# A decoder layer in float32 on one core: the last units of the first attention take the scores of four heads in one block instead of two blocks of a pair

## The chip, the cores and the metric

The program runs on one core of a Trainium2 chip. The metric is the device time of one execution in microseconds (us). Three timed runs of the kernel before are given, and one profiled execution, from which all rows below are read. TensorE is called PE, VectorE DVE, ScalarE ACT, GpSimd POOL; the engines run their own instruction streams in order and meet through semaphores.

## The reference, cut to what matters

A decoder layer on `x` of 2 sequences of 512 tokens, width 1024: a first causal self-attention, a second attention with its own reads and writes of the state, and a gated feed-forward part of inner width 2752; after each of the three, the sum with its input is normalised. The change touches the first part alone:

```python
def _L0_attn_ref(x, Wq, bq, Wk, bk, Wv, bv, Wo, bo):
    h, hd = (32, 32)
    q = (x @ Wq.T + bq).reshape(b, l, h, hd).transpose(0, 2, 1, 3)
    k = (x @ Wk.T + bk).reshape(b, l, h, hd).transpose(0, 2, 1, 3)
    v = (x @ Wv.T + bv).reshape(b, l, h, hd).transpose(0, 2, 1, 3)
    scores = jnp.einsum('bhqd,bhkd->bhqk', q, k) / math.sqrt(hd)
    scores = jnp.where(causal, scores, -jnp.inf)
    att = jax.nn.softmax(scores, axis=-1)
    out = jnp.einsum('bhqk,bhkd->bhqd', att, v)
    return out.transpose(0, 2, 1, 3).reshape(b, l, d) @ Wo.T + bo
```

## The kernel before, in words

The first attention (`self_attention`) has 32 heads of 32 columns. It goes over 8 groups of 4 heads, and in each group over 8 units: a unit is one block of 128 queries of one sequence, so units 0 to 3 see 128, 256, 384 and 512 keys, and units 4 to 7 the same again for the second sequence. For a unit `s` the stages are:

1. Scores (`score_products`, L189): three terms (q and k are each split into an upper and a lower part), each one matmul per head. A head occupies 32 rows of PE, head `j` the rows from `32*j`. The first term of head `j` waits until the exponential of the same head of unit `s-1` is done, since the scores of all units use one buffer `sa_S`.
2. Peaks (`extrema`, L250, on DVE): mask and extremum of each head's scores, one custom instruction per head and a short read of its accumulator. It gives the shift for the exponential.
3. Exponentials (L240, on ACT), one instruction per head with the row sums, and a reciprocal of the sums on DVE for each pair of heads (`inverses`, L309).
4. Normalising (`fused_norm`, L357, on POOL), in place, one instruction per head, released to PE by pairs.
5. Turning (`turn_pair`, L206, on PE): the probabilities of each head are transposed into `sa_T`, which has room for two heads, and lifted out of it (`lift`, L231): heads 0, 1 and 2 by DVE, head 3 by ACT. The turning of head 0 waits until head 2 of the unit before was lifted, that of head 2 until head 0 was lifted.
6. Value products (`value_products`, L219, on PE), whose result ACT copies out (L297) and DVE subtracts for the lower part (L338).

`fused_tensor`, `fused_scalar` and `fused_vector` write these stages out as a pipeline: in step `s` the scores of unit `s` are taken, unit `s-1` is turned (`T_LAG`), and unit `s-2` has its value products (`PV_LAG`). Between the parts of a step PE does pieces of the projections of the next group's q, k and v (`beside`, L667), in an order fixed by a plan of 16 steps that runs 10 steps ahead of the units. In the last group there is no next group, so from its unit 3 on, `(16 - 10) // 2`, no projection stands beside the units. In those five units, called alone, the order differs: on PE

```python
        for pair in range(2):
            if alone:
                score_products(pe, A, Q, g, s, PAIRS[pair])
            ...
            if late:
                turn_pair(pe, A, C, gt, u, pair)
```

and on DVE the peaks of heads 2 and 3 come after the lifts of heads 0 and 1 of the unit before and after the reciprocals of the first pair (L324 to L330). Units that are not alone have all four heads' scores in one block on PE, and all four peaks ahead of the lifts on DVE. After unit 7 of the last group two steps without scores empty the pipeline, and a barrier ends the phase; the next phase (`cross_read`) begins with loads from DRAM.

Of the kernel before, what the change touches and what calls it, by code (L numbers as in the profile page):

```python
# [24 lines left out]
UNITS = BATCH * QB  # L25
# [232 lines left out]
def fused_tensor(pe, A, Q, before, C, g, ended=False, alone_from=UNITS, beside=nothing, inputs_ready=nothing,  # L258
                 values_ready=nothing):

    for s in range(PV_LAG if ended else UNITS):
        late = None if ended and s >= T_LAG else behind(g, s, T_LAG)
        alone = not ended and s >= alone_from
        if not ended:
            inputs_ready(g, s)
            if not alone:
                score_products(pe, A, Q, g, s, range(H4))
# [3 lines that stand above are left out]
            beside(2 * s + pair)  # L271
            if late:
                gt, u = late
                pe.wait_ge(A.probs_ready, gt * 2 * UNITS + 2 * u + pair + 1)
                turn_pair(pe, A, C, gt, u, pair)
            if pair == 0 and (at := behind(g, s, PV_LAG)):
                values_ready(*at)
                go, u = at
                since(pe, A.out_hi, go, UNITS, u)
                since(pe, A.out_lo, go, UNITS, u)  # L280
                value_products(pe, A, A.O[:, 0:P], go, u, Q.v if s >= PV_LAG else before.v)
# [235 lines left out]
def projection_plan():  # L517

    plan = []
    for half in range(2):
        for k in range(3):
            n = 3 * half + k
            pieces = PIECES[n]
            plan += [("product", n, piece, pieces) for piece in range(pieces)]
            if k == 0:
                plan.append(("turn", half, 0, 1))
    return plan


PLAN = projection_plan()
LEAD = len(PLAN) // 2 + 2
# [6 lines left out]
def self_attention(nc, mem, sem, C, X, scratch, rope):  # L540
# [4 lines left out]
    with ExitStack() as ctx:  # L545
# [35 lines left out]
        def staged(m, half):  # L581

            at = half if m == 2 else m
            return vt[:, at * SEQ:(at + 1) * SEQ]

        def has_next(g, more):

            return not isinstance(g, int) or g + more <= LAST

        def ahead(g, step):  # L590

            at = step + LEAD
            return (g, at) if at < len(PLAN) else (g + 1, at - len(PLAN))

        with nc.Block() as block:
# [58 lines left out]
            @block.tensor  # L654
            def _(pe):
                def product(p, n, piece, pieces):

                    m, half = OF_PRODUCT[n % 3], n // 3
                    at = slice(half * SEQ, (half + 1) * SEQ)
                    if piece == 0 and half == 0:  # L660
                        pe.wait_ge(w_split, 3 * p + n + 1)
                    terms = [(w, x, c) for c in range(KC) for w, x in ((wh, xh), (wl, xh), (wh, xl))]
                    for k in range(piece * len(terms) // pieces, (piece + 1) * len(terms) // pieces):
                        w, x, c = terms[k]
                        if isinstance(p, int) and p == 0 and n == 0 and k % 3 == 0:
                            pe.wait_ge(x_lo, c + 1)
                        last = pe.matmul(bank[:, :], w[:, m, c, :], x[:, c, at], start=(k == 0),  # L667
                                         stop=(k == len(terms) - 1), skip_group_check=True)
                    if piece == pieces - 1:
                        last.then_inc(proj_ready, 1)  # L670

                def drained(p, n, turns):

                    if n or not isinstance(p, int) or p:
                        pe.wait_ge(proj_out, 6 * p + n)
                    if turns or not isinstance(p, int) or p:
                        pe.wait_ge(v_ready, 2 * p + turns)

                def beside(p, step):
                    if not has_next(p, 0):  # L680
                        return
                    kind, n, piece, pieces = PLAN[step]
                    if kind == "product":
                        if piece == 0:
                            drained(p, n, n // 3 + (n % 3 > 0))
                        product(p, n, piece, pieces)
                    else:
                        pe.wait_ge(proj_out, 6 * p + 3 * n + 1)
                        for k in range(QB):
                            t = QB * n + k  # L690
                            last = pe.transpose(bank[:, k * P:(k + 1) * P], vt[:, t * P:(t + 1) * P], C.ident[:, :])
                        last.then_inc(v_turned, 1)

                def inputs_ready(g, u):

                    if u % QB == 0:
                        b = u // QB
                        pe.wait_ge(proj_hi, 4 * g + 2 * (b + 1))
                        pe.wait_ge(proj_lo, 4 * g + 2 * (b + 1))

                def values_ready(g, u):
                    if u % QB == 0:
                        pe.wait_ge(v_ready, 2 * g + u // QB + 1)

                def group(g, r):
                    fused_tensor(pe, A, sets[r], sets[1 - r], C, g,
                                 alone_from=UNITS if has_next(g, 1) else (len(PLAN) - LEAD) // 2,
                                 beside=lambda step: beside(*ahead(g, step)),
                                     inputs_ready=inputs_ready, values_ready=values_ready)

                for step in range(LEAD):
                    beside(0, step)
                over_groups(pe, SELF_GROUPS, group)
                fused_tensor(pe, A, sets[0], sets[1], C, SELF_GROUPS, ended=True, values_ready=values_ready)

# [61 lines left out]
            @block.vector  # L777
            def _(dve):
                for c in range(KC):
                    dve.wait_ge(x_hi, c + 1)  # L780
                    dve.tensor_tensor(xl[:, c, :], xraw[c], xh[:, c, :].bitcast(F32),  # L781
                                      ALU.subtract).then_inc(x_lo, 1)

                def beside(p, r, step, wanted):

                    if not has_next(p, 0) or PLAN[step][0] != wanted:
                        return
                    kind, n, piece, pieces = PLAN[step]
                    Q = sets[r]
                    if kind == "product" and piece == pieces - 1 and n % 3:  # L790
                        m, half = OF_PRODUCT[n % 3], n // 3
                        at = slice(half * SEQ, (half + 1) * SEQ)
                        hi, lo = ((Q.qh, Q.ql), (Q.kh, Q.kl))[m]
                        dve.wait_ge(proj_hi, 4 * p + 2 * half + n % 3)
                        dve.tensor_tensor(lo[:, at], staged(m, half), hi[:, at].bitcast(F32),
                                          ALU.subtract).then_inc(proj_lo, 1)
                    if kind == "turn":
                        dve.wait_ge(v_turned, 2 * p + n + 1)
                        dve.tensor_copy(Q.v[:, QB * n:QB * (n + 1), :],
                                        bank[:, :].rearrange("p (c n) -> p c n", c=QB)).then_inc(v_ready, 1)  # L800

                def out_free(g, r):
                    dve.wait_ge(stored_lo[r], 8 * (g - r) + 16)

                def group(g, r):
                    def aside(step, wanted):
                        p, at = ahead(g, step)
                        beside(p, r if step + LEAD < len(PLAN) else 1 - r, at, wanted)

                    fused_vector(dve, A, C, g, r, scale, oh, ol, out_free,  # L810
                                 alone_from=UNITS if has_next(g, 1) else (len(PLAN) - LEAD) // 2, beside=aside)

                for step in range(LEAD):
                    beside(0, 0, step, PLAN[step][0])
                    if PLAN[step][0] == "turn":
                        rope_angles(dve, rope, pos_loaded, rope_order, rope_reduced)
                over_groups(dve, SELF_GROUPS, group)
                fused_vector(dve, A, C, SELF_GROUPS, 0, scale, oh, ol, out_free, ended=True)

# [1501 lines left out]
```

## Time and profile before

| | |
|---|---|
| three timed runs, median (lowest to highest) | 1700.84 us (1699.94 to 1708.0) |
| the profiled execution, its own time | 1704.4 us |
| its span, first to last instruction | 1702.6 us |
| mean granted clock of PE, as a share of full speed | 0.918 |
| PE busy | 1470.7 us (86%) |
| DVE busy | 1034.7 us (61%) |
| ACT busy | 657.7 us (39%) |
| POOL busy | 391.2 us (23%) |
| the stretch of the alone units, first scores of unit 3 to the start of the next phase's work | 465.9 to 512.9 us of the span |

Busy time is averaged over phases with different limits. What the change is worth is read from the stretch of the alone units, at 465.9 us and later.

### The profile page before, as it was taken

What the parts mean: (1) busy time and instruction counts of PE and PEld (TensorE: products, weight loads), DVE (VectorE), ACT (ScalarE), POOL (GpSimd) and SP (SyncE); (2) the same over time, 40 slices, a digit from 0 to 9 for tenths busy, and PEclk for the clock granted to TensorE, in tenths of its full rate; (3) what the DMA queues carried; (4) which work ended last, traced back from release to release, by engine and by line L of the source; (5) the groups of instructions that cost most, each with busy time, mean ns of one, the idle gap of its engine ahead of it and who ended that gap; (6) DMA issues with size and microseconds to landing.
All of it is one profiled execution on the core that took longest, in us unless ns stands there. A gap on an engine that the chain in (4) does not pass through costs nothing. (4 is left out here: it accounts for less than half of the span.)

```text
span 1702.6 us, 26002 instructions
## 1 busy us (share of the span) xinstructions
PE 1470.7 (86%) x8930; PEld 1118.1 (66%) x8930; DVE 1034.7 (61%) x2252; ACT 657.7 (39%) x1560; POOL 391.2 (23%) x511
## 2 busy tenths in 40 slices
PE   6999999999975989558867879738999999999994
PEld 4777777777753877435544656516777777777773
DVE  4555555555553466348848577566776666666667
ACT  4555556455531111136635565524222222222212
POOL 2453555445331444213310100100000000000004
PEclk9999999999956999569987989868999999999997
DMA  4110111010007553231235201014221221222107
GB/s 173 38 63 2 64 65 51 14 63 26 26 22 235 180 160 129 75 124 64 76 116 181 50 26 25 25 49 149 76 73 57 68 72 57 69 74 74 62 2 198
DMA packets 72988, 134.05 MB, mean 79 GB/s; under 512 B 7318, under 2 KB 46248, under 8 KB 72104
## 3 DMA queue, kind: packets, MB, share of 16 engines
q1 hardware_dynamic: 71144, 124.15, 21.9%
q0 software_dynamic: 1728, 8.39, 2.5%
q8 instruction: 68, 1.11, 0.3%
q14 instruction: 48, 0.39, 0.1%
HBM read 94.78 MB, written 33.55 MB: 75 GB/s over the span
## 5 line engine op out<-in xcount | busy, mean ns | idle before, releaser
L1925 PE MATMUL ffn_GU<-x2h,ffn_hi 128*128 128x512 f32 x704 | 277.7, 394 | 3.6 <-issue 3.6
L1925 PE MATMUL ffn_GU<-x2l,ffn_hi 128*128 128x512 f32 x704 | 275.2, 391 | 0.0
L357 POOL TENSOR_TENSOR sa_probs<-sa_probs,sa_inverse 128x128 f32<-128x128 f32 (+3 forms) x256 | 176.8, 720 | 219.1 <-DVE sa_inverse L309 218.2
L667 PE MATMUL sa_projected<-xh,wh 128*128 128x512 f32 x384 | 161.4, 420 | 17.5 <-DVE xl L781 12.2
L2034 ACT ACTIVATE ffn_gate<-ffn_GU,ffn_scales 128x512 f32<-128x512 f32 x44 | 30.3, 689 | 346.1 <-PE ffn_GU L1925 346.1
L240 ACT ACTIVATE sa_probs<-sa_S,sa_shift 128x128 f32<-128x128 f32 (+3 forms) x256 | 131.9, 524 | 67.6 <-DVE sa_shift L250 67.1
L667 PE MATMUL sa_projected<-xl,wh 128*128 128x512 f32 x384 | 155.1, 404 | 0.0
L667 PE MATMUL sa_projected<-xh,wl 128*128 128x512 f32 x384 | 154.9, 403 | 0.0
L1941 PE MATMUL Y<-ffn_hi,ffn_hh 128*128 128x512 f32 x352 | 144.3, 410 | 11.5 <-DVE ffn_raw L2155 3.9
L1925 PEld LDWEIGHTS ffn_GU<-x2h,ffn_hi 128*128 128x128 f32 x704 | 132.6, 188 | 32.0 <-issue 3.9
L1925 PEld LDWEIGHTS ffn_GU<-x2l,ffn_hi 128*128 128x128 f32 x704 | 132.6, 188 | 27.4
L231 DVE COPY sa_probs_t<-sa_T 128x128 f32<-128x128 f32 (+2 forms) x192 | 88.2, 486 | 98.3 <-PE sa_T L206 97.8
L250 DVE CUSTOM_DVE_ANT_0 sa_S<-sa_S,causal 128x128 f32<-128x128 f32 (+3 forms) x256 | 118.9, 520 | 37.0 <-PE sa_S L189 33.6
L1941 PE MATMUL Y<-ffn_hi,ffn_hl 128*128 128x512 f32 x352 | 141.3, 401 | 0.0
L1889 POOL DMA_DIRECT2D x_then_sums<-scratch_x x8 | 6.9, 866 | 517.3 <-DVE x_then_sums L2145 517.3
L2119 DVE TENSOR_TENSOR x_then_sums<-x_then_sums,Y 128x1024 f32<-128x1024 f32 x72 | 87.0, 1220 | 37.5 <-PE Y L1941 37.5
L206 PE MATMUL sa_T<-ident,sa_probs 128*128 128x128 f32 x640 | 98.7, 287 | 7.3 <-DVE sa_probs_t L231 6.1
L667 PEld LDWEIGHTS sa_projected<-xh,wh 128*128 128x128 f32 x384 | 73.1, 190 | 48.5 <-issue 27.4
L206 PEld LDWEIGHTS sa_T<-ident,sa_probs 128*128 128x128 f32 x640 | 80.8, 147 | 27.1 <-issue 10.3
L240 ACT ACTIVATE xa_probs<-xa_S,xa_shift 128x128 f32<-128x128 f32 (+3 forms) x128 | 66.5, 526 | 61.7 <-DVE xa_shift L250 48.9
L1941 PEld LDWEIGHTS Y<-ffn_hi,ffn_hh 128*128 128x128 f32 x352 | 67.5, 192 | 33.9 <-DVE x_then_sums L2119 7.1
L2104 DVE SCALAR_TENSOR_TENSOR ffn_h<-ffn_GU,ffn_scales,ffn_gate 128x512 f32<-128x512 f32 x44 | 33.0, 751 | 92.5 <-ACT ffn_gate L2034 92.5
(243 smaller groups left out, 2935.1 us busy)
## 6 DMA issues: line engine op xcount, KB each, us to landing
ffn_raw<-in_ffn SPq DMA_DIRECT2D x66, 512.0 KB, 3.7
wraw<-in_wqkv SPq DMA_DIRECT2D x24, 512.5 KB, 4.4
scratch_o_hi<-oh SPq DMA_DIRECT2D x8, 512.0 KB, 2.9
scratch_o_lo<-ol SPq DMA_DIRECT2D x8, 512.0 KB, 4.0
woraw<-in_wo SPq DMA_DIRECT2D x8, 512.0 KB, 5.8
oh_t<-scratch_o_hi SPq DMA_DIRECT2D x8, 512.0 KB, 4.7
ol_t<-scratch_o_lo SPq DMA_DIRECT2D x8, 512.0 KB, 6.0
x_t<-in_x SPq DMA_DIRECT2D x8, 512.0 KB, 6.5
```

The costliest lines, as they stand in the source:

```text
L206: last = pe.transpose(A.T[:, j % 2, kc, :], A.probs[:, u % RING, j, kc * P:(kc + 1) * P], C.ident[:, :])
L231: eng_copy(A.probs_t[:, u % RING, j, 0:n, :], A.T[:, j % 2, 0:n, :]).then_inc(A.lifted_s if lifted_by_scalar(j) else A.lifted_v, 1)
L240: act.activation(A.probs[:, s % RING, j, 0:n], A.S[:, j, 0:n], ACT.Exp, bias=A.shift[:, s % RING, j:j + 1], scale=-1.0, accum_out=A.sums[: ...
L250: dve.tensor_tensor_reduce(A.S[:, j, 0:n], A.S[:, j, 0:n], C.causal[:, SEQ - n:SEQ], -scale, FAR, ALU.add, ALU.min, accum_out=A.shift[:, s ...
L357: last = pool.tensor_tensor(p, p, A.inverse[:, u % RING, j:j + 1].broadcast_to((P, n)), ALU.mult)
L667: last = pe.matmul(bank[:, :], w[:, m, c, :], x[:, c, at], start=(k == 0), stop=(k == len(terms) - 1), skip_group_check=True)
L1889: pool.dma_start(acc[:, t, :], scratch["x2"][t], accum_op=ALU.add).then_inc(x2_added[t], 16)
L1925: last = pe.matmul(bank, w[s][m][:, c * P:(c + 1) * P], x[:, c, at], start=(n == 0), stop=(n == len(terms) - 1))
L1941: last = pe.matmul(Y[t % 2][:, at], h[:, s, t * P:(t + 1) * P], w[s][2][:, at], start=(n == 0), stop=(n == len(terms) - 1))
L2034: act.activation(gate[:, pos % 2, :], G[th], ACT.Silu, scale=scales[:, s, 0:1]).then_inc(gate_ready, 1)
L2104: dve.scalar_tensor_tensor(hf[:, pos % 2, :], U[th], scales[:, s, 1:2], gate[:, pos % 2, :], ALU.mult, ALU.mult).then_inc(h_ready, 1)
L2119: dve.tensor_tensor(acc[:, t, :], acc[:, t, :], Y[t % 2][:, :], ALU.add).then_inc(added, 1)
```

## The change

`alone_from` becomes `UNITS`, 8, in both the PE and the DVE stream, so no unit is alone any more. The code of the units with projections beside them is now used for units 3 to 7 of the last group too. ACT, POOL and the DMA queues keep their streams.

```diff
                 def group(g, r):
                     fused_tensor(pe, A, sets[r], sets[1 - r], C, g,
-                                 alone_from=UNITS if has_next(g, 1) else (len(PLAN) - LEAD) // 2,
+                                 alone_from=UNITS,
                                  beside=lambda step: beside(*ahead(g, step)),
...
                     fused_vector(dve, A, C, g, r, scale, oh, ol, out_free,
-                                 alone_from=UNITS if has_next(g, 1) else (len(PLAN) - LEAD) // 2, beside=aside)
+                                 alone_from=UNITS, beside=aside)
```

On PE, in the last group, unit 6 (384 keys) with the end of unit 5's score block ahead of it; `sa_S` rows are scores, `sa_T` rows the turning of the unit before, `sa_O` rows the value products of the unit before that, and `x2` or `x4` is the number of heads:

```order
 L206 MATMUL sa_T<-ident,sa_probs 128x128 x2
-L189 MATMUL sa_S<-kh,qh 128x384 x2
-L189 MATMUL sa_S<-kh,ql 128x384 x2
-L189 MATMUL sa_S<-kl,qh 128x384 x2
+L189 MATMUL sa_S<-kh,qh 128x384 x4
+L189 MATMUL sa_S<-kh,ql 128x384 x4
+L189 MATMUL sa_S<-kl,qh 128x384 x4
 L206 MATMUL sa_T<-ident,sa_probs 128x128 x4
 L219 MATMUL sa_O<-sa_probs_t,v 32x128 x4
-L189 MATMUL sa_S<-kh,qh 128x384 x2
-L189 MATMUL sa_S<-kh,ql 128x384 x2
-L189 MATMUL sa_S<-kl,qh 128x384 x2
```

The second block of three terms, behind the value products, is gone; the first holds all four heads.

On DVE, step 6 of the last group from the first two lifts of unit 5 (`128x256 x2`) on; a row `sa_S,sa_shift` is one head's peak and the row after it the read of its accumulator:

```order
 L231 COPY sa_probs_t<-sa_T 128x256 x2
 L309 RECIPROCAL sa_inverse<-sa_sums 128x2
-L250 ISA sa_S,sa_shift<-sa_S,causal 128x384
-L250 ISA sa_shift 128x1
-L250 ISA sa_S,sa_shift<-sa_S,causal 128x384
-L250 ISA sa_shift 128x1
-L338 TENSOR_TENSOR ol<-sa_O,oh 128x128
+L338 TENSOR_TENSOR ol<-sa_O,oh 128x128
+L309 RECIPROCAL sa_inverse<-sa_sums 128x2
 L231 COPY sa_probs_t<-sa_T 128x256
-L309 RECIPROCAL sa_inverse<-sa_sums 128x2
```

The peaks of unit 6's second pair no longer stand behind the first two lifts of unit 5; all four stand ahead of them. The second reciprocal now precedes the third lift.

## Rows read from the trace of the kernel before

**Rows 1.** Windows: stretch, length, busy of each engine, PEclk, DMA share, GB/s.
```profile
470.00:472.00 2.00, 0.89 (x10) 0.58 (x9) 1.43 (x5) 1.13 (x3) 1.90 (x2) 0.86 0.00 0
...
480.00:485.00 5.00, 5.00 (x52) 3.38 (x50) 2.61 (x13) 1.49 (x6) 1.94 (x4) 0.50 0.01 2
...
504.00:507.00 3.00, 2.23 (x36) 1.86 (x38) 0.96 (x2) 0.59 (x1) 0.00 (x0) 0.74 0.00 0
```

**Rows 2.** Timeline of PE, a four-head block of the last group but one: start, us, instruction.
```profile
408.89 0.50 PE L189 MATMUL sa_S<-kh,qh 32*128 32x512 f32 x4
...
409.46 0.40 PE L189 MATMUL sa_S<-kl,qh 32*128 32x512 f32 x4
```

**Rows 3.** Timeline of PE, the last group from unit 3 on.
```profile
465.89 0.50 PE L189 MATMUL sa_S<-kh,qh 32*128 32x512 f32 x2
...
466.46 0.39 PE L189 MATMUL sa_S<-kl,qh 32*128 32x512 f32 x2
...
473.41 1.94 PE L206 MATMUL sa_T<-ident,sa_probs 128*128 128x128 f32 x8 [2.52 <-DVE sa_probs_t L231]
...
476.72 0.47 PE L189 MATMUL sa_S<-kh,qh 32*128 32x128 f32 x2
...
477.55 1.97 PE L206 MATMUL sa_T<-ident,sa_probs 128*128 128x128 f32 x8
479.45 0.58 PE L189 MATMUL sa_S<-kh,qh 32*128 32x256 f32 x2
...
481.02 1.93 PE L219 MATMUL sa_O<-sa_probs_t,v 128*32 128x128 f32 x32
482.88 0.58 PE L189 MATMUL sa_S<-kh,qh 32*128 32x256 f32 x2
...
483.82 0.69 PE L206 MATMUL sa_T<-ident,sa_probs 128*128 128x128 f32 x2
484.43 0.69 PE L189 MATMUL sa_S<-kh,qh 32*128 32x384 f32 x2
...
488.11 0.69 PE L189 MATMUL sa_S<-kh,qh 32*128 32x384 f32 x2
...
489.37 1.11 PE L206 MATMUL sa_T<-ident,sa_probs 128*128 128x128 f32 x4
490.41 0.79 PE L189 MATMUL sa_S<-kh,qh 32*128 32x512 f32 x2
...
495.00 0.79 PE L189 MATMUL sa_S<-kh,qh 32*128 32x512 f32 x2
...
496.58 1.54 PE L206 MATMUL sa_T<-ident,sa_probs 128*128 128x128 f32 x6
500.23 1.94 PE L206 MATMUL sa_T<-ident,sa_probs 128*128 128x128 f32 x8 [2.11 <-DVE sa_probs_t L231]
...
506.28 1.08 PE L219 MATMUL sa_O<-sa_probs_t,v 128*32 128x128 f32 x32 [0.77 <-ACT sa_probs_t L231]
```

**Rows 4.** Timeline of DVE, the same stretch.
```profile
467.54 0.69 DVE L250 CUSTOM_DVE_ANT_0 sa_S<-sa_S,causal 128x512 f32<-128x512 f32 x1
...
468.79 1.02 DVE L231 COPY sa_probs_t<-sa_T 128x384 f32<-128x384 f32 x2
...
489.63 0.57 DVE L250 CUSTOM_DVE_ANT_0 sa_S<-sa_S,causal 128x384 f32<-128x384 f32 x1 [1.15 <-PE sa_S L189]
490.12 0.14 DVE L250 DVE_READ_ACCUMULATOR2_ANT sa_shift<- 128x1 f32 x1
...
496.84 0.70 DVE L250 CUSTOM_DVE_ANT_0 sa_S<-sa_S,causal 128x512 f32<-128x512 f32 x1 [1.98 <-PE sa_S L189]
```

**Rows 5.** Timeline of POOL, to the first instruction of the next phase.
```profile
470.10 2.04 POOL L357 TENSOR_TENSOR sa_probs<-sa_probs,sa_inverse 128x512 f32<-128x512 f32 x2 [3.09 <-DVE sa_inverse L309]
...
512.93 0.98 POOL L1127 MEMSET v_pad<- 128x512 f32 x2 [10.66 <-POOLq L2234]
```

**Rows 6.** Timeline of ACT, the exponential of unit 6's third head.
```profile
490.35 0.58 ACT L240 ACTIVATE sa_probs<-sa_S,sa_shift 128x384 f32<-128x384 f32 x1 [2.07 <-DVE sa_shift L250]
```

## The prediction, on record before the run

> **What bounds the kernel now.** I read the busy totals first (the table): PE is busy 86% of the span, so over the whole kernel it is the bound, but such an average says nothing of the 47 us that the change touches. So I took the granted clock and the busy times by stretches next [rows 1], then the timeline of each engine from unit 3 of the last group on [rows 3 to 6]. In the rows 1 the clock falls within 470 to 472 (0.86 on average, with PE idle more than half of the time), stands at 0.50, that is 1.2 GHz, at 480 to 485 although PE counts as busy all through, and is back at 2.4 GHz only within 504 to 507. So the alone units run at half clock from unit 4 on. In the rows 3, follow the first scores of each unit: 479.45, 484.43 and 490.41 for units 5, 6, 7, and after that only the emptying of the pipeline. In brackets stand PE's waits: 2.52 us ahead of the turning of unit 3 at 473.41 and 2.11 us ahead of that of unit 7 at 500.23, each for a lift on DVE. So the stretch is a chain that goes back and forth between PE and the other engines; neither side is the bound alone. The phase ends in a barrier: the first POOL work of the next one stands at 512.93 behind 10.66 us of idle time [rows 5]. Nothing of the next phase overlaps, so what the chain gains reaches the end in full.
>
> **What goes away on PE.** Per alone unit one block of three terms. How long is a block of four heads against one of two? At full clock the third term of four heads starts 0.57 us after the first (408.89 to 409.46) [rows 2], of two heads also 0.57 us (465.89 to 466.46) [rows 3], both with 512 keys. So two more heads cost nothing there. At half clock the trace has only pairs. The bounds are a four-head block as long as one pair block (the second pair free), and as long as two (nothing removed). I take the first, as the equal pair of rows shows the heads running side by side. The second blocks, from their start to the next PE instruction [rows 3], are: unit 4 477.55 - 476.72 = 0.83, unit 5 483.82 - 482.88 = 0.94, unit 6 489.37 - 488.11 = 1.26, unit 7 496.58 - 495.00 = 1.58. Sum 4.61 us, unit 3's aside.
>
> The Trainium skill (TensorE: Matmul & The Clock Gate, "Measured speedup vs the span model") says that tiles in different row groups run concurrently and gives 3.07 times for four of 32 rows. The rows 2 and 3 agree as far as two against four heads go.
>
> **What is added.** Two waits become longer. The scores of unit s now wait for all four exponentials of unit s-1, and the first lifts of unit s-1 stand on DVE behind four peaks instead of two. Peaks cost, for two heads of 512 keys, 468.79 - 467.54 = 1.25 us, and for 384 keys 0.49 us a head [rows 4]. Behind these lifts wait PE's turning of the second pair (the buffer has two places) and the reciprocal, hence POOL and the next turning. No DMA is issued by any instruction that moves, and ACT and POOL keep their order.
>
> **Step by step along the chain.**
>
> 1. Unit 3 to the turning of unit 3 (473.41 before). Four peaks from 467.54 end at 467.54 + 2.50 = 470.04; from the first lift to POOL's start the rows 4 and 5 give 470.10 - 468.79 = 1.31, so POOL starts at 471.35 and its 2.04 us end at 473.4. Unit 4's scores are held up by the lifts, about 1.25 us, but before PE waited 2.52 us after them, so this is absorbed. The old wait for a lift is replaced by one for POOL that ends at the same time. Gain 0.
> 2. Turning of unit 3 to the scores of unit 5: before 479.45 - 473.41 = 6.04, PE at work throughout; without the 0.83 block 5.21. **Gain 0.83.**
> 3. Unit 5 to unit 6: before 4.98. Without the block 4.04. The lifts behind four peaks of 256 keys come before PE gets there, since value products of 1.93 us (481.02) lie between. **Gain 0.94.**
> 4. Unit 6 to unit 7: before 490.41 - 484.43 = 5.98. Now the value products of unit 4 are short, and PE waits: scores to first peak 489.63 - 488.11 = 1.52, four peaks about 2.0, a lift of 256 keys at most 0.51 (half of the 1.02 for two of 384 keys), then the second turning 490.41 - 489.37 = 1.04. Sum 5.07. The four exponentials, 0.72 us behind the first peak (490.35) and 0.58 us each [rows 6], end at 1.52 + 0.72 + 4 x 0.58 = 4.56, ahead of that. **Gain 0.91.**
> 5. Unit 7 to its own turning: before 500.23 - 490.41 = 9.82. Now scores to first peak 496.84 - 495.00 = 1.84, four peaks 2.50, lifts and reciprocal 1.31, POOL 2.04: 7.69. What was late before, a third lift behind the second pair's peaks and exponentials, is no longer so; POOL is the last. **Gain 2.13.**
> 6. The emptying, 500.23 on, is the same work. Its last value products took 1.08 us at full clock (506.28) against 1.93 us at half clock (481.02) [rows 3]. If the clock comes back later against the work, this gives back 0.85; the rows don't decide it, and I put 0.4.
>
> Sum: 0.83 + 0.94 + 0.91 + 2.13 - 0.4 = 4.4 us. The profiled execution's own time is 1704.4, which becomes 1700.0. It lay 3.6 us above the median of the three runs; the sum is a difference and holds for either, so the median of 1700.84 becomes 1696.4. I predict **1696.5 us**. The spread of those runs (1699.94 to 1708.0) says that 0.5%, 8.5 us, is about what a measurement here can tell from no change; 4.4 us is 0.26%, so the verdict expected is "same".
>
> **The rivals.**
>
> *A: DVE eats it (slower).* The lifts of unit s-1 stand behind two more peaks in every unit. If PE reaches the second turning before those lifts everywhere, and the removed blocks had filled time in which PE would have waited anyway, the price is two peaks a unit: 1.25 for units 3 and 7, 0.98 for unit 6, and by the same slope about 0.75 and 0.5 for 5 and 4, together 4.7 us, and the median 1705.5. It decides from the point at which PE ends the value products before the fourth peak ends; by step 4 this holds for unit 6 and by the rows not for unit 5. Against it: in unit 6 the unit is still shorter as a whole, since its wait is less than the two blocks it follows.
>
> The Trainium skill (TensorEngine Tiling, "PSUM Bottleneck") says that packing heads speeds up PE but not the reading of PSUM, which may become the bottleneck. This speaks against the change; by it the peaks and exponentials would set the pace, which is the mechanism of rival A. The trace agrees for units 6 and 7, where steps 4 and 5 are set by peaks, lifts and POOL.
>
> *B: the gain is not there at the end.* The blocks are as long as two at half clock (the other bound), or the clock in the next phase moves against its work by as much as is won. Then 0 within 2 us: 1699 to 1703.
>
> *C: the clock.* If PE, now with less of waiting in between, were granted 2.4 GHz early in the stretch, most of its half-clock work on the chain would halve. On the chain after 473.4 lie some 19 us of PE work (before: 476.72 - 473.41, 482.88 - 479.45, 490.41 - 489.37 and their like, without the blocks), so up to 9.5 us more than the 4.4, and 1687. Against it: the clock stayed at 0.50 in 480 to 485 with PE counted busy throughout [rows 1], and four heads side by side make PE's work less, not more. A rise for a part of the stretch gives 1.5 to 3 us.
>
> **How the numbers follow.** The steps as written (gain of 3 to 6 us): 0.64. Rival B, between 1699 and 1703: 0.18. Rival A in part or whole, 1703 to 1706, and beyond that only with disturbances: 0.09. Rival C in part or whole, 1686 to 1692: 0.09. The bound of the unknown block (nothing removed) takes away 4.6 and leaves about 1701; the clock's 0.85 is in. I give 1691.0 to 1702.5, which leaves out A, most of C and the ends of B. Faster by over 0.5% needs 1692.3 or less: most of C and a little of the forecast's tail, 0.07. Slower by over 0.5% needs 1709.3, more than A's whole price: 0.03. Same: 0.90.
>
> **What would show it.** Right: five score blocks of `x4`, each as long as a pair's block before; scores of units 5, 6, 7 about 0.8, 1.8 and 2.7 us earlier; the turning of unit 7 near 495.4, released by POOL; no wait for a lift of 2 us ahead of it. Wrong in step 4 if the second turning of unit 5 isn't held up by a lift; wrong in the first cost if `x4` blocks at half clock last nearly twice a pair's; wrong as a whole if the stretch shrinks and the barrier, or the next phase, does not move with it, or if the granted clock differs in the stretch.

## The result, and the profile after

| | before | after |
|---|---|---|
| median of the timed runs | 1701.93 us (1696.38 to 1709.44, 22 runs) | 1695.4 us (1692.88 to 1702.57, 22 runs) |
| ratio, 95% interval | | 0.9965 [0.9952, 0.9978] |
| the profiled execution: its time, span, mean granted clock | 1704.4, 1702.6, 0.918 | 1702.57, 1700.8, 0.922 |

The change is 0.35% faster (0.22% to 0.48%): a gain, and inside the 0.5% called "no change" here. A second set of 12 runs of the same kernel gave 0.9953 [0.9937, 0.9968].

In the profile I measure one stretch throughout: from the first scores of unit 3 of the last group to the first POOL work of the next phase. Before it is 512.93 - 465.89 = 47.04 us [rows 3, 5]. The timeline of PE after the change, from those scores on:

```profile
465.34 0.50 PE L189 MATMUL sa_S<-kh,qh 32*128 32x512 f32 x4
...
470.24 0.92 PE L206 MATMUL sa_T<-ident,sa_probs 128*128 128x128 f32 x6 [2.44 <-DVE sa_probs_t L231]
471.10 0.33 PE L189 MATMUL sa_S<-kh,qh 32*128 32x128 f32 x4
...
472.81 1.97 PE L206 MATMUL sa_T<-ident,sa_probs 128*128 128x128 f32 x8 [0.96 <-POOL sa_probs L357]
...
478.04 0.42 PE L189 MATMUL sa_S<-kh,qh 32*128 32x256 f32 x4
...
478.63 0.49 PE L206 MATMUL sa_T<-ident,sa_probs 128*128 128x128 f32 x2
479.05 1.08 PE L219 MATMUL sa_O<-sa_probs_t,v 128*32 128x128 f32 x32
480.83 0.43 PE L206 MATMUL sa_T<-ident,sa_probs 128*128 128x128 f32 x2 [0.70 <-DVE sa_probs_t L231]
481.19 0.71 PE L189 MATMUL sa_S<-kh,qh 32*128 32x384 f32 x4
...
485.04 1.08 PE L206 MATMUL sa_T<-ident,sa_probs 128*128 128x128 f32 x4 [1.75 <-DVE sa_probs_t L231]
486.05 0.80 PE L189 MATMUL sa_S<-kh,qh 32*128 32x512 f32 x4
...
487.63 1.22 PE L206 MATMUL sa_T<-ident,sa_probs 128*128 128x128 f32 x6
...
491.17 1.08 PE L206 MATMUL sa_T<-ident,sa_probs 128*128 128x128 f32 x6 [1.74 <-DVE sa_probs_t L231]
493.73 1.97 PE L206 MATMUL sa_T<-ident,sa_probs 128*128 128x128 f32 x8 [1.48 <-POOL sa_probs L357]
...
499.67 1.08 PE L219 MATMUL sa_O<-sa_probs_t,v 128*32 128x128 f32 x32 [0.77 <-ACT sa_probs_t L231]
```

All score blocks are `x4`, and the last, at 1.2 GHz, lasts 487.63 - 486.05 = 1.58 us, as long as a pair's block before. The waits in brackets have changed their kind: the 2.52 and 2.11 us for the third lift [rows 3] are gone, PE now waits for the first lifts (2.44, 0.70, 1.75 and 1.74 us, behind four peaks) and for POOL (0.96 and 1.48). The timeline of POOL ends:

```profile
491.64 4.03 POOL L357 TENSOR_TENSOR sa_probs<-sa_probs,sa_inverse 128x512 f32<-128x512 f32 x4 [3.09 <-DVE sa_inverse L309]
506.32 0.98 POOL L1127 MEMSET v_pad<- 128x512 f32 x2 [10.65 <-POOLq L2234]
```

The stretch is 506.32 - 465.34 = **40.98 us, 6.06 less**, and 6.06 of 1702 is 0.36%, the measured ratio. What the forecast did not have is in the granted clock (windows: stretch, length, busy of PE, PEld, DVE, ACT, POOL, PEclk, DMA share, GB/s):

```profile
470.00:472.00 2.00, 1.60 (x18) 1.18 (x18) 1.45 (x6) 1.26 (x4) 1.29 (x2) 0.83 0.00 0
...
474.00:476.00 2.00, 2.00 (x28) 1.36 (x26) 1.41 (x3) 0.00 (x0) 1.10 (x2) 0.50 0.04 8
476.00:480.00 4.00, 4.00 (x58) 3.11 (x54) 2.15 (x8) 1.37 (x5) 1.16 (x4) 0.73 0.00 0
480.00:485.00 5.00, 2.54 (x33) 1.50 (x26) 4.06 (x20) 3.58 (x16) 2.32 (x4) 1.00 0.01 2
485.00:490.00 5.00, 4.39 (x38) 2.91 (x38) 3.07 (x12) 2.29 (x7) 3.18 (x4) 0.66 0.00 0
490.00:495.00 5.00, 2.35 (x12) 1.90 (x13) 2.49 (x9) 2.19 (x8) 3.36 (x4) 0.68 0.01 3
```

It falls at the same place, but comes back to 2.4 GHz within 476 to 480, after PE had worked from 472.81 on without a wait, and again later for a while. Before it stood at 0.50 to past 504 [rows 1]. Work without a wait does not explain the rise: before the change PE did not wait from 473.41 [rows 3] to 485.24 + 0.52 = 485.76 either, and the clock stayed at half. The timeline of PE before:

```profile
485.24 0.52 PE L189 MATMUL sa_S<-kl,qh 32*128 32x384 f32 x2
486.51 1.09 PE L206 MATMUL sa_T<-ident,sa_probs 128*128 128x128 f32 x4 [0.75 <-DVE sa_probs_t L231]
```

The profiled spans differ by 1.8 us only, though the stretch alone gave 6.06. Behind it the same work took 1700.8 - 506.32 = 1194.5 us in this execution and 1187.5 in the second profile of the same kernel; for the kernel before it was 1189.7 and 1188.0. So what lies behind varies by several us with no change in it, and the stretch is the better measure; the many timed runs agree with it.

### The profile page after: what moved, and what is told of

It reads as the page before. It is cut to its first block and busy times, and to the rows that moved or that the text cites. A ratio compares the mean times of both kernels' runs of the same rounds, so it can differ in the third digit from the quotient of the medians.

```text
span 1700.8 us, 26002 instructions
## 1 busy us (share of the span) xinstructions
PE 1463.7 (86%) x8930; PEld 1113.6 (65%) x8930; DVE 1034.0 (61%) x2252; ACT 658.0 (39%) x1560; POOL 391.1 (23%) x511
```

## The experiments

Stretches and ratios of all runs (a ratio is to the kernel before, with its 95% interval). "Dummies" are matmuls that nobody reads, put where PE waited, so that the clock stays up. The first expectations (the change again, PE alone, DVE alone, reciprocal first) measure the stretch to the end of the last subtraction instead, which lies 4.9 us earlier: 42.1 us before (507.71 + 0.29 is its end on DVE), 36.1 with the change.

| kernel | unit 3's scores to next phase | stretch, us | ratio |
|---|---|---|---|
| before | 465.89 to 512.93 | 47.04 | |
| before again | 465.48 to 512.52 | 47.04 | |
| the change | 465.34 to 506.32 | 40.98 | 0.9965 [0.9952, 0.9978] |
| the change again | 463.75 to 504.69 | 40.94 | 0.9953 [0.9937, 0.9968] |
| PE alone | 465.43 to 506.20 | 40.77 | 0.9965 [0.9948, 0.9983] |
| DVE alone | 463.97 to 514.34 | 50.37 | 1.0017 [1.0000, 1.0033] |
| the change for units 3 to 5 | 465.31 to 505.72 | 40.41 | 0.9963 [0.9945, 0.9981] |
| reciprocal first | 465.45 to 502.31 | 36.86 | 0.9946 [0.9925, 0.9967] |
| before, dummies | 465.46 to 504.13 | 38.67 | 0.9951 [0.9932, 0.9969] |
| the change, dummies | 465.93 to 501.50 | 35.57 | 0.9925 [0.9898, 0.9953] |
| reciprocal first, dummies | 465.34 to 499.56 | 34.22 | 0.9923 [0.9896, 0.9949] |
| PE alone, dummies | 465.38 to 505.20 | 39.82 | 0.9966 [0.9950, 0.9983] |
| PE alone, fewer dummies | 465.40 to 503.36 | 37.96 | 0.9955 [0.9938, 0.9972] |
| DVE alone, dummies | 464.13 to 505.81 | 41.68 | 0.9986 [0.9965, 1.0008] |

**Do the stretches repeat?** The kernels as they are; no edit.

> The change as it was, again, to see what repeats. Stretch (first scores of unit 3 to the end of the last subtraction of unit 7): 42.1 us before, 36.1 us in the first profile of the change. If the gain is in the stretch's order of work, the stretch is 35 to 38 us again whatever the phases behind it do, and the ratio is near 0.9965. If it was a lucky clock in one profile, the stretch varies by 3 us or more.

> The kernel before, once more, for a second profile. Stretch from the first scores of unit 3 to the first POOL work of the next phase: 47.04 us in the first profile, granted clock 0.50 from 472 to 505. If the half clock belongs to the order in pairs, it repeats, 46 to 48 us; if the first profile was an unlucky one, the clock rises somewhere in the stretch and it is 42 to 45 us.

Both repeat to within 0.05 us, and with them the clock: the windows of the kernel before, second profile, and of the change, second profile, are

```profile
472.00:500.00 28.00, 23.64 (x163) 16.23 (x164) 15.51 (x59) 11.48 (x42) 11.33 (x17) 0.50 0.01 2
```

```profile
472.00:500.00 28.00, 20.67 (x226) 14.88 (x224) 15.77 (x53) 11.01 (x39) 12.23 (x18) 0.74 0.01 2
```

The long half clock repeats with the kernel before, and the early rise with the change (0.71 and 0.74), in two profiles each.

**The two halves of the change.** PE alone, on the change:

```diff
                     fused_vector(dve, A, C, g, r, scale, oh, ol, out_free,
-                                 alone_from=UNITS, beside=aside)
+                                 alone_from=UNITS if has_next(g, 1) else (len(PLAN) - LEAD) // 2, beside=aside)
```

> The part on PE alone: four heads in one block, DVE in its old order (peaks of two heads, lifts, reciprocal, peaks of the other two). Theory (the removed second blocks on PE's chain are the gain): most of it stays, the scores of unit 5 again about 0.8 us earlier, but the peaks of heads 2 and 3 behind the lifts hold the exponentials and so the next scores; stretch 37.5 to 40 us, 2 to 4.5 us less than before. Rival (the gain comes from the order on DVE, the early reciprocal and the third lift behind it): stretch near that of before, 41 to 42 us.

DVE alone, on the change:

```diff
                     fused_tensor(pe, A, sets[r], sets[1 - r], C, g,
-                                 alone_from=UNITS,
+                                 alone_from=UNITS if has_next(g, 1) else (len(PLAN) - LEAD) // 2,
```

> The part on DVE alone: PE takes pairs as before, DVE has all four peaks ahead of the lifts. Theory: the price of rival A without its return. DVE waits for the second pair's scores, which PE takes behind the value products, and the lifts stand behind that; stretch 44 to 47 us, 2 to 5 us more than before. Rival (order on DVE is the gain): stretch 38 to 41 us.

PE alone has the whole gain, 47.04 - 40.77 = 6.27 us where the theory expected 2 to 4.5. The rival, that the order on DVE by itself is the gain, falls: by itself it costs 50.37 - 47.04 = 3.3 us, within the 2 to 5 expected. This has the mechanism of rival A in it, lifts that stand behind four peaks, and more: the last two peaks wait for PE's second score block, which the change does not have. So it is not yet rival A's price in the change. In the timeline of PE with DVE alone, these are the waits ahead of the turning of second pairs:

```profile
477.95 1.16 PE L206 MATMUL sa_T<-ident,sa_probs 128*128 128x128 f32 x8 [1.66 <-DVE sa_probs_t L231]
484.45 0.44 PE L206 MATMUL sa_T<-ident,sa_probs 128*128 128x128 f32 x2 [1.36 <-DVE sa_probs_t L231]
...
490.18 1.08 PE L206 MATMUL sa_T<-ident,sa_probs 128*128 128x128 f32 x4 [1.76 <-DVE sa_probs_t L231]
499.06 1.51 PE L206 MATMUL sa_T<-ident,sa_probs 128*128 128x128 f32 x6 [2.16 <-DVE sa_probs_t L231]
```

But the clock differed too. With PE alone it stood a little higher than in the change (first row PE alone, second the change; the change's second profile had 0.74):

```profile
472.00:500.00 28.00, 22.03 (x222) 15.41 (x226) 17.89 (x63) 12.29 (x44) 13.21 (x18) 0.76 0.01 2
```

```profile
472.00:500.00 28.00, 20.70 (x209) 15.21 (x213) 16.57 (x60) 11.78 (x42) 13.79 (x19) 0.71 0.01 2
```

The equal stretches are also not made of equal steps. From unit 7's scores (485.17) to its own turning PE alone took 9.28 us against the change's 7.68, with PE waiting for the third lift:

```profile
494.45 1.94 PE L206 MATMUL sa_T<-ident,sa_probs 128*128 128x128 f32 x8 [2.79 <-DVE sa_probs_t L231]
```

It was 0.8 to 0.9 us shorter in each of the steps 2, 3 and 6. So equal stretches did not yet say that the order on DVE is worth nothing.

**Only three units.** On the change, in the call for PE and in the one for DVE:

```diff
-                                 alone_from=UNITS,
+                                 alone_from=UNITS if has_next(g, 1) else 6,
```

> The change for units 3, 4 and 5 of the last group alone; units 6 and 7 take pairs again on PE and DVE. If the gains of the steps stand by themselves (0.05, 0.86, 1.83 up to the scores of unit 6, then 1.12, 2.14 and 0.1 behind it), the scores of unit 6 come 2.7 us earlier than before and the stretch is 44 to 44.6 us. If the granted clock, which rose in the change ahead of unit 5's scores, carries over, it is shorter, 41 to 43 us.

40.41 us: both expectations missed, it is even 0.6 shorter than the whole change, at about the same clock (0.73 over 472 to 500). The timeline of PE shows where:

```profile
480.55 0.44 PE L189 MATMUL sa_S<-kh,qh 32*128 32x384 f32 x2
...
483.89 0.50 PE L189 MATMUL sa_S<-kh,qh 32*128 32x512 f32 x2
...
493.90 1.94 PE L206 MATMUL sa_T<-ident,sa_probs 128*128 128x128 f32 x8 [2.11 <-DVE sa_probs_t L231]
```

From unit 7's scores to its own turning it took 493.90 - 483.89 = 10.01 us, 2.33 more than the change, and the wait for the third lift is back. But from unit 6's scores to unit 7's it took 483.89 - 480.55 = 3.34 us against 4.86, without the change's 1.75 us for a lift ahead of unit 5's second turning; and up to unit 6's scores it was 0.61, behind unit 7's turning 0.77 shorter. So the gains of single units do not add up.

**The clock taken out of the comparison.** Dummies for the kernel before (for the others the same with their counts; a key of `WARM` is twice the step plus the pair, its value the number of dummies, and `WARM_ENDED` holds those of the emptying):

```diff
+                WARM, WARM_ENDED = {8: 10, 10: 2, 12: 4, 14: 4}, {0: 8}
+
+                def dummies(n):
+                    for _ in range(n):
+                        pe.matmul(bank[:, :], wh[:, 0, 0, :], xh[:, 0, 0:SEQ], start=True, stop=True,
+                                  skip_group_check=True)
...
-                                 beside=lambda step: beside(*ahead(g, step)),
+                                 beside=lambda step: (beside(*ahead(g, step)), warm(g, step)),
```

> The kernel before (pairs) with idle-time matmuls: in the last group PE takes dummy matmuls of 512 columns into the free projection bank where it waited (10 ahead of the turning of unit 3, 2, 4 and 4 ahead of those of units 4, 5 and 6, 8 ahead of that of unit 7). Their output is read by nobody. Theory that the clock is a large part of what differs: the granted clock stays at 1.0 for most of the stretch, which shrinks from 47.0 to 39 to 43 us, as much as the change did without any change of order. Rival (order alone counts, the half clock costs little as PE waits anyway): 46 to 48 us or more.

> The change with such dummies (9 and 6 and 6 ahead of the second turnings of units 2, 5 and 6, 3 each in steps 4 and 5, 5 ahead of the turning of unit 7). At full clock a second score block costs less (0.57 to 0.9 us instead of 0.83 to 1.58), so by the theory that the order is worth about 4.8 at half clock and some 2.7 at full, the stretch is 36 to 39 us and 2 to 3.5 us shorter than that of the kernel before with dummies. Rival (the change works through the clock alone): equal to the kernel before with dummies within 1 us.

The granted clock is 1.00 over 472 to 500 with the kernel before and 0.95 with the change (it falls at the end, when PE is done):

```profile
472.00:500.00 28.00, 23.05 (x257) 15.96 (x255) 17.87 (x64) 12.51 (x45) 13.24 (x18) 1.00 0.02 5
```

```profile
472.00:500.00 28.00, 21.56 (x263) 15.01 (x255) 16.91 (x62) 12.33 (x44) 14.38 (x20) 0.95 0.10 39
```

Both stretches lie 0.3 to 0.4 us below what was expected. 47.04 becomes 38.67 with no change of order: the half clock cost 8.4 us of this stretch, more than the change gained. With the clock held up, the change is 38.67 - 35.57 = **3.1 us** better. Its 6.06 us are so 3.1 of order at full clock and 3.0 of loss to the half clock that is smaller after the change (8.4 before, 5.4 after). The second score blocks at full clock, in the timeline of PE of the kernel before with dummies, are 0.49, 0.55, 0.72 and 0.89 us, 2.65 together. That lies near those 3.1, but it is not what they are made of, as the steps at full clock show further down:

```profile
474.77 0.32 PE L189 MATMUL sa_S<-kh,qh 32*128 32x128 f32 x2
...
475.26 1.09 PE L206 MATMUL sa_T<-ident,sa_probs 128*128 128x128 f32 x8
...
479.49 0.39 PE L189 MATMUL sa_S<-kh,qh 32*128 32x256 f32 x2
...
480.04 0.44 PE L206 MATMUL sa_T<-ident,sa_probs 128*128 128x128 f32 x2
...
483.64 0.44 PE L189 MATMUL sa_S<-kh,qh 32*128 32x384 f32 x2
...
484.36 0.66 PE L206 MATMUL sa_T<-ident,sa_probs 128*128 128x128 f32 x4
...
488.96 0.50 PE L189 MATMUL sa_S<-kh,qh 32*128 32x512 f32 x2
...
489.85 0.87 PE L206 MATMUL sa_T<-ident,sa_probs 128*128 128x128 f32 x6
```

**The halves again, at full clock.** Counts 5, 10, 3, 3, 4, 4, 2 and 8 for PE alone; 9, 3, 6, 7, 8 and 5 for DVE alone.

> Four-head blocks on PE with the old order on DVE, and dummy matmuls in PE's waits (5, 10, 3, 3, 4, 4, 2 in steps 7, 8 and 11 to 15, 8 ahead of the turning of unit 7), so that the clock is no longer part of the comparison. At the natural clock PE alone took a stretch as short as the whole change (40.8 against 41.0 us). If the order on DVE is truly worth nothing, the stretch is that of the change with dummies, 35.6 us, within 0.5. If the equal stretches hid a clock that stood higher with PE alone (0.76 against 0.71 over 460 to 520), the order on DVE is worth 1.5 to 2.5 us at full clock and the stretch is 37 to 38 us.

> Pairs on PE with all four peaks ahead of the lifts on DVE, with dummies (9, 3, 6, 7, 8 in steps 7, 8, 11, 13, 15, 5 ahead of the turning of unit 7). By the theory that the DVE order pays only where the second scores come early, its price against the kernel before with dummies (38.7 us) stays 2.5 to 4 us: 41 to 43 us. If its price at the natural clock (50.4 against 47.0 us) was a matter of the clock, the stretch is within 1 us of 38.7.

DVE alone costs 41.68 - 38.67 = 3.0 us at full clock, 3.3 at the natural one. The run of PE alone, 39.82 us, fits neither expectation and is spoilt: its ten dummies behind unit 4's scores end only as the turning of unit 3 starts, 9.41 us behind unit 3's scores, against 472.96 - 465.43 = 7.53 without them:

```profile
472.35 2.60 PE L710 MATMUL sa_projected<-xh,wh 128*128 128x512 f32 x10
474.79 1.04 PE L206 MATMUL sa_T<-ident,sa_probs 128*128 128x128 f32 x8
```

With dummies only where that order had PE waiting, some of them between the heads of a score block (`idle` issues them, ahead of head 2):

```diff
             if term == 0:
+                if j == 2:
+                    idle(g, u)
```

> PE alone with dummies again, placed only where that order's own profile showed PE waiting (4 in step 7, 2 and 3 in steps 8 and 13, 4, 3 and 1 between heads 1 and 2 of the scores of units 4, 6 and 7, 9 ahead of the turning of unit 7): in the run before, ten dummies held up the turning of unit 3 by about 1.9 us (9.41 us behind unit 3's scores against 7.53 without). If the DVE order is worth 1.5 to 2.5 us at full clock, the stretch is 37 to 38 us; if it is worth nothing, 35 to 36 us.

37.96 us, as expected if the order on DVE is worth something, at a clock of 1.00 all through. So at full clock PE's part alone gives 0.7, DVE's alone takes 3.0, and both together give 3.1: the order on DVE is worth 2.4 us once PE delivers all four heads at once, and harms without. That equal stretches at the natural clock (40.77 and 40.98) meant equal orders was wrong.

By the prediction's steps, the three kernels with dummies took, in us:

| step | before | the change | PE alone, fewer dummies |
|---|---|---|---|
| 1, to the turning of unit 3 | 7.53 | 7.47 | 7.54 |
| 2, to unit 5's scores | 3.29 | 3.02 | 3.11 |
| 3, to unit 6's scores | 4.12 | 3.13 | 3.00 |
| 4, to unit 7's scores | 4.54 | 4.45 | 4.70 |
| 5, to the turning of unit 7 | 8.57 | 7.00 | 9.00 |
| 6, the emptying | 10.62 | 10.50 | 10.61 |

What PE alone gains stands in step 3. Half of the 3.1 us of the change (1.57), and 2.0 of the 2.4 of the order on DVE, stand in step 5. Ahead of the turning of unit 7, PE waits for the third lift in the kernel before and with PE alone, and for POOL in the change (the rows in this order):

```profile
493.51 1.06 PE L206 MATMUL sa_T<-ident,sa_probs 128*128 128x128 f32 x8 [0.92 <-DVE sa_probs_t L231]
```

```profile
492.75 1.06 PE L208 MATMUL sa_T<-ident,sa_probs 128*128 128x128 f32 x8 [0.89 <-DVE sa_probs_t L233]
```

```profile
484.00 0.50 PE L189 MATMUL sa_S<-kh,qh 32*128 32x512 f32 x4
...
491.00 1.09 PE L206 MATMUL sa_T<-ident,sa_probs 128*128 128x128 f32 x8 [0.47 <-POOL sa_probs L357]
```

**The next link.** In step 5 POOL stands behind the reciprocal, and that behind two lifts. For units 3 to 7 of the last group (`early`):

```diff
+        if early:
+            inverses(s, 0)
         if late:
             for j in (0, 1):
                 lift(dve.tensor_copy, A, *late, j, dve)
         if alone:
             inverses(s, 0)
             peaks(s, 1)
-        elif not ended:
+        elif not ended and not early:
             inverses(s, 0)
```

> The change, and in units 3 to 7 of the last group the reciprocal of the first pair stands ahead of the first two lifts on DVE instead of behind them. Theory (step 5 and the wait ahead of the turning of unit 7 go over peaks, lifts, reciprocal, POOL): POOL starts earlier by the two lifts, about 1.0 us at units 3 and 7, 0.5 to 0.7 at 5 and 6; the turning of units 3 and 7, which POOL released, comes 0.5 to 1 us earlier each; stretch 1 to 2 us shorter than the change's. Rival (PE and its lifts set the pace): the same stretch within 0.5 us.

> The change with the first reciprocal ahead of the lifts, and with the dummies of the run beside it. If the 4.1 us that the early reciprocal gave over the change (40.9 to 36.9 us of the stretch) were partly the clock, which stood at half for 10 us there against 17 to 20, the gain over the change with dummies is smaller, 1 to 2 us; stretch 35 to 37 us. If they are order alone, 4 us again: 32 to 34 us.

36.86 us, 4.1 less than the change where 1 to 2 were expected. With dummies it is 34.22 (below the 35 to 37 expected) against 35.57, 1.35 less, and that is within the 1 to 2: this is the order's worth at full clock, and the other 2.8 came with the clock (0.84 over 472 to 500 against 0.71):

```profile
472.00:500.00 28.00, 19.43 (x240) 13.97 (x240) 16.79 (x61) 12.51 (x44) 13.05 (x18) 0.84 0.08 31
```

The two kernels with dummies are the fastest of all, 0.9925 and 0.9923 of the kernel before; their intervals do not tell them from each other.

## Why the prediction was right or wrong

The time, 1695.4 against 1696.5 us predicted, lay in the range, and the sign and the verdict came as forecast. But the prediction named a granted clock that differs in the stretch as a sign that it is wrong as a whole, and the clock did differ: the account of the change by order alone, with the half clock of before, was wrong, and that its sum came near is partly luck. The steps, by the starts of PE behind unit 3's scores, before and after:

| step | forecast gain | measured |
|---|---|---|
| 1, to the turning of unit 3 | 0 | 0.05 |
| 2, to unit 5's scores | 0.83 | 0.81 |
| 3, to unit 6's scores | 0.94 | 1.83 |
| 4, to unit 7's scores | 0.91 | 1.12 |
| 5, to the turning of unit 7 | 2.13 | 2.14 |
| 6, the emptying | -0.4 | 0.11 |
| sum | 4.4 | 6.06 |

- The cost of a four-head block, bounded from both sides, was the lower bound: 1.58 us at half clock, as for a pair.
- Step 1 held in its mechanism: unit 4's scores came 471.10 - 465.34 = 5.76 us behind unit 3's, about 1.3 later than before, and the turning of unit 3 waited for POOL and started as before.
- Step 3 failed. I wrote that the lifts come before PE gets there because 1.93 us of value products lie between. They took 1.08 us, since the clock was back at 2.4 GHz, and PE then did wait, 0.70 us, for a lift. (At the 1.93 us of half clock they would have ended at 479.05 + 1.93 = 480.98, behind the lift that let PE go on at 480.83; that is an estimate.) The step took 481.19 - 478.04 = 3.15 us instead of 4.04, the clock giving more than the wait took.
- Step 4 named the right wait (1.75 us for a lift); 4.86 us against 5.07.
- Step 5 is a sum of rows of before, 7.69 us, and measured 493.73 - 486.05 = 7.68, released by POOL as said. PE alone confirms what it said of the third lift: with the old order on DVE that wait stays. That the number fits so well needed the clock: the chain starts with PE's score block, and this ran at half clock after the change too. At full clock, in the change with dummies, the step took 491.00 - 484.00 = 7.00 us.
- Step 6 took the clock into account in the wrong direction: the last value products ran at full clock as before (1.08 us), and the emptying gained 0.11 us instead of giving back 0.4.
- Rival C was given 0.09 and came true in part. Its counterargument, that less work for PE makes an early rise unlikely, was wrong: the rise repeated. The forecast's 4.8 us for steps 1 to 5 were an order's worth with both kernels at half clock; measured at full clock the order is worth 3.1 in all, and the difference in clock brought the rest.
- Rival B did not come: the barrier moved with the stretch, and the timed runs show its gain.
- Rival A's mechanism exists, in the waits of 1.75 and 1.74 us for lifts behind four peaks, but its balance does not: with four heads at once the order on DVE gains 2.4 us at full clock, and only with pairs on PE does it cost 3.0 to 3.3. The Trainium skill (TensorEngine Tiling (Array Packing), "PSUM Bottleneck") says that packing speeds up PE but not the reading of PSUM, which may become the bottleneck. The trace agrees in these two waits, for lifts that read PSUM, though they do not eat the gain.

Open: why the clock rose early with four-head blocks and not with pairs. DVE alone, with pairs, also showed 0.62 over 472 to 500, so the pairs by themselves don't settle it. A comparison with both kernels held at half clock was not tried, so what the order is worth there is not shown.

## What to carry to other kernels

Two orders of a chain that goes back and forth between engines are compared with the granted clock held equal; here matmuls in PE's idle time did it, and without them the clock doubled one gain, tripled another and hid a difference of 2.4 us. Try the halves of a change singly, since one half can cost without the other. A dummy only belongs where the profile of that very order shows PE waiting.

## What the runs showed of the hardware that I had not expected

In a stretch where PE waits often, half clock was dearer than any order tried: 8.4 of 47.0 us. The Trainium skill (TensorE: Matmul & The Clock Gate, "Why this matters for your kernels") says that idle gaps between bursts of matmuls bring the clock down to half and advises dense work; the trace agrees, with 0.50 to 1.00 over 472 to 500 and 47.04 to 38.67 us by twenty-eight matmuls whose results nobody reads. The clock was at half in 480 to 485 while PE counted as busy for 5.00 of 5.00 us [rows 1], so the busy share of the profile does not show which level will be granted. There the dense work that the page advises did not bring 2.4 GHz by itself, and the measurement decides: in the kernel before, the clock stood at 1.00 once the waits were filled.
